# Criss-cross attention on 8 cores: the transposed lines of a row group spread between its projections

### What is the reference?

```python
B, C, H, W = (4, 512, 128, 128)       # CQ = C // 8
q = einsum('oc,bchw->bohw', Wq, x) + bq
k = einsum('oc,bchw->bohw', Wk, x) + bk
v = einsum('oc,bchw->bohw', Wv, x) + bv
energy_H = einsum('bchw,bciw->bhwi', q, k)     # masked to -inf on its diagonal
energy_W = einsum('bchw,bchj->bhwj', q, k)
attn = softmax(concatenate([energy_H, energy_W], axis=-1), axis=-1)
attn_H, attn_W = attn[..., :h], attn[..., h:]
out = einsum('bciw,bhwi->bchw', v, attn_H) + einsum('bchj,bhwj->bchw', v, attn_W)
return gamma[0] * out + x
```

### Which lines change?

In a step of TensorE the first transposed line of group g + 3 goes between its two projections, the second behind both, and the third, which odd groups alone have, stays where all of them were: between the exps' transposes and the energies. ScalarE copies the first line (when it is one of its own) ahead of pt_row, and its others behind it as before. VectorE's order stays.

```diff
@@ ScalarE
+            def turn_even(g, first=0, past=LINES):
+                for r in g.turned_lines()[first:past]:
+                    if g.turned(r) % 2 == 0:
+                        keep_turned(g, r)
...
+                if turn:
+                    turn_even(turn, 0, 1)
                 if weigh:
                     pt_high(weigh)
-                for r in turn.turned_lines() if turn else ():
-                    if turn.turned(r) % 2 == 0:
-                        keep_turned(turn, r)
+                if turn:
+                    turn_even(turn, 1)
@@ TensorE
+            def turn_x(g, first=0, past=LINES):
+                for r in g.turned_lines()[first:past]:
+                    transpose_x(g, r)
...
                 if project:
                     project_other(project)
+                    turn_x(project, 0, 1)
                     project_own(project)
+                    turn_x(project, 1, 2)
                 if weigh:
                     transpose_exps(weigh)
                 if project:
-                    for r in project.turned_lines():
-                        transpose_x(project, r)
+                    turn_x(project, 2)
                 if energy:
                     energies(energy)
```

### What does the profiler show before the change?

How to read it: one execution, slowest core, us unless ns; L and a number is a source line. 1 busy time by engine, 2 the same in 40 slices (tenths; PEclk the granted TensorE clock), 3 DMA queues, 4 the chain that set the end, 5 groups by cost and what they waited for, 6 DMA issues and landing times.

```text
span 516.5 us, 10814 instructions; the slowest of 8 cores (514.2 to 516.5 us)
## 1 busy us (share of the span) xinstructions
PE 485.8 (94%) x3074; PEld 367.3 (71%) x3074; DVE 312.5 (60%) x621; ACT 195.2 (38%) x557; POOL 219.9 (43%) x268
## 2 busy tenths in 40 slices
PE   2999999999999999975999999999999999999996
PEld 1766666666666666634888878888888888887884
DVE  0255555444545555556767686767776777768672
ACT  0434343433334333462444244424442444234420
POOL 1222221222222222254744755475656665566560
PEclk9999999999999999996999999999999999999999
DMA  7999999999999998966465586557755775568222
GB/s 190 317 333 338 288 300 288 296 289 293 287 315 287 297 296 254 322 197 162 164 167 166 157 246 185 157 168 226 206 156 177 196 206 174 181 175 237 91 83 81
DMA packets 26767, 115.53 MB, mean 224 GB/s; under 512 B 3262, under 2 KB 3262, under 8 KB 16606
## 3 DMA queue, kind: packets, MB, share of 16 engines
q1 hardware_dynamic: 26710, 114.83, 74.1%
HBM read 81.20 MB, written 33.55 MB: 222 GB/s over the span
## 4 chain that ended last, share of the span: by engine, by line
PE 90%; ACT 3%; DVE 3%; issue 2%; DMA 2%; SPq 0%; ACTq 0%; DVEq 0%
PE ps_y L806 12%; PE ps_y L917 11%; PE ps_y L919 11%; PE ps_y L918 11%; PE ps_z L865 11%; PE ps_t L907 6%; PE ps_y L799 6%; PE ps_t L873 6%; PE ps_p L851 3%; PE ps_z L890 3%; PE ps_z L892 3%; PE ps_z L891 3%; PE ps_e L835 2%; PE ps_e L830 2%; DMA tiles<-x_rows 2%
## 5 line engine op out<-in xcount | busy, mean ns | idle before, releaser
L431 POOL TENSOR_TENSOR x_lo<-tiles,x_hi 128x512 fp32r<-128x512 f32 x64 | 82.6, 1294 | 105.4 <-ACT x_hi L518 105.3
L425 POOL COPY qk_own<-qk_row 64x128 f32<-64x128 f32 x128 | 51.5, 402 | 172.4 <-DVE qk_row L594 159.6
L917 PE MATMUL ps_y<-wv_hi,t_hi 128*128 128x512 f32 x256 | 105.9, 414 | 0.0
L919 PE MATMUL ps_y<-wv_hi,t_lo 128*128 128x512 f32 x256 | 100.4, 392 | 0.0
L918 PE MATMUL ps_y<-wv_lo,t_hi 128*128 128x512 f32 x256 | 99.8, 390 | 0.0
L525 ACT ACTIVATE t_hi<-ps_t 128x512 fp32r<-128x512 f32 x64 | 38.1, 595 | 148.8 <-PE ps_t L907 148.7
L671 DVE COPY x_turned<-ps_t 128x512 f32<-128x512 f32 x40 | 27.7, 691 | 107.8 <-PE ps_t L873 107.8
L437 POOL TENSOR_TENSOR xb<-tiles,gbv 128x512 f32<-128x512 f32 x64 | 82.6, 1292 | 1.2 <-DVE ost L706 1.2
L706 DVE SCALAR_TENSOR_TENSOR ost<-ps_y,scale,xb 128x512 f32<-128x512 f32 x64 | 48.0, 750 | 45.0 <-PE ps_y L919 43.7
L806 PE MATMUL ps_y<-tiles,wqk 128*128 128x256 f32 x256 | 65.6, 400 | 0.0
L676 DVE TENSOR_TENSOR t_lo<-ps_t,t_hi 128x512 fp32r<-128x512 f32 x64 | 44.1, 689 | 26.8 <-ACT t_hi L525 26.6
(11 more groups left out here) (65 smaller groups left out, 712.0 us busy)
## 6 DMA issues: line engine op xcount, KB each, us to landing
tiles<-x_rows SPq DMA_DIRECT2D x31, 1024.0 KB, 10.3
row_sums<-ost SPq DMA_DIRECT2D x64, 256.0 KB, 8.0
tiles<-x_cols SPq DMA_DIRECT2D x16, 1024.0 KB, 9.4
tiles<-row_sums SPq DMA_DIRECT2D x15, 1024.0 KB, 8.3
out<-ost SPq DMA_DIRECT2D x15, 1024.0 KB, 6.1
x_lines_in<-x_lines SPq DMA_DIRECT2D x16, 512.0 KB, 9.2
x_lines_in<-x_lines SPq DMA_DIRECT2D x16, 256.0 KB, 8.8
tiles<-x_rows SPq DMA_DIRECT2D x4, 256.0 KB, 8.0
```

The source lines that it names most:

```text
L425: nc.gpsimd.tensor_copy(own[half_rows(odd), g.n * PAIRS + pair], new[half_rows(pair), odd]).then_inc(own_ok, 1)
L431: nc.gpsimd.tensor_tensor(x_lo[:, r, :], x_col(c, r), f32(x_hi[:, r, :]), ALU.subtract).then_inc(xcl_ok, 1)
L917: nc.tensor.matmul(bank, t_hi[:, r, l], wv_hi[:, ck, :], start=ck == 0, stop=False)
L919: last = nc.tensor.matmul(bank, t_lo[:, r, l], wv_hi[:, ck, :], start=False, stop=ck == CK - 1)
```

### What were the times without the change?

| what | value |
|---|---|
| time before, median of 3 runs | 517.36 us (516.89 to 518.79) |
| time of the profiled execution | 518.06 us |
| its span, slowest core (all: 514.2 to 516.5) | 516.5 us |
| TensorE busy | 485.8 us (94%) |
| VectorE busy | 312.5 us (60%) |
| ScalarE busy | 195.2 us (38%) |
| GpSimd busy | 219.9 us (43%) |
| from 180 to 220 us: TensorE busy, granted clock, DMA share | 38.51 of 40 us, 1.00, 0.96 |

### Faster or slower?

Slower: a run takes 0.74% more time than it did.

| what | before | after |
|---|---|---|
| time, median | 517.39 us (6 runs, 516.89 to 518.79) | 521.32 us (6 runs, 520.41 to 522.50) |
| ratio | | 1.0074, 95% interval 1.0055 to 1.0093 |
| spans of the eight cores in the profiled execution | 514.2 to 516.5 us | 517.8 to 520.7 us |
| TensorE's granted clock, mean of each core | 0.988 to 0.993 | 0.990 to 0.992 |

The kernel got 3.9 us slower: the way that was forecast and inside the stated range, at its low end, but less than half of the 9 us.

The account below looks back on a forecast made before the run. TensorE was taken to set the row stage's pace, waiting only for evictions. Fifteen two-line groups losing 0.85 us and fifteen three-line groups gaining 0.23 us gave 12.8 - 3.4 = +9 on 517.4: 526 us, range 520.5 to 529.

Parts of the forecast that it names:

- the 9 us: Row stage, fifteen groups of each kind: net slowdown of 12.8 - 3.4 = +9 us, giving about 526 us.
- The main cause: Row energies wait for ScalarE's copy to pt_row: 0.85 us new in two-line groups, 0.37 us open in three-line groups.
- The prediction's 1.07 us: Row stage: energies can't start before 1.07 us after the exps' transposes start, against 0.22 us for unhindered work.
- what it set against it: Unhindered 0.22 us in two-line groups; in three-line groups one remaining line of 0.48 us and a removed wait of about 0.60.
- What the change removes: Three-line groups: the third line's wait for the first line's PSUM bank, 0.54 to 0.65 us, vanishes.
- The failed step: TensorE, row stage: an unhindered pair of lines takes 0.96 us, start-to-start of the pair and the energies behind it.
- all three terms: Per group: removed third-line wait about 0.60 us; new copy wait 0.85 us with two lines, 0.37 us with three.
- The count: Fifteen groups of each kind have both projections and exps: 15 x 0.85 - 15 x 0.23.
- That the transfers don't set the pace: Row stage, 20 to 228 us: TensorE waits for no transfer, only for evictions.
- That ScalarE and VectorE are idle when the first line comes: Row stage: both engines are idle when the first line arrives, so nothing else moves much.
- The rival: Copy of pt_row released sooner or its wait absorbed; removed waits of 9 us count fully: about 509 us; faster, chance 0.06.

### Why the direction was right and the size wrong

**The main cause, and it was foreseen.** A step is TensorE's round for one row group, and transposes two lines of x or three. After the change TensorE has too little left to do between the transposes of the exps and the row energies. The energies reuse the PSUM bank of these transposes, and can only start when ScalarE has copied it out: 0.53 us until the copy starts, 0.38 us of copy, 0.15 us until TensorE is released, 1.06 us in all. Before, two transposed lines filled this time in the steps that have two, and now nothing does: such a step went from 6.15 to 6.89 us. Three runs show it. With the copy done twice, 0.28 us longer, both kinds of step grew by 0.27 to 0.28 us. With the change kept in the three-line steps alone the kernel took 511.6 us. With only the first line moved, so that one or two lines remain as cover, it took 509.2 us. The kernel before takes 517.4 and the changed one 521.3 us. The prediction's 1.07 us for this wait held; what it set against it did not.

**What the change removes.** The third line of a three-line step used to wait until the bank of the first was emptied. This wait did vanish, as forecast, but it was mis-sized: I took a pair of unhindered lines as 0.96 us and so the wait as 0.54 to 0.65 us. A pair takes 0.87 to 0.88 us when work of its own shape follows (measured with both lines put behind the own projection). The third line started 1.50 and 1.61 us after the pair, so the wait was 1.50 - 0.87 = 0.63 and 1.61 - 0.87 = 0.74 us.

**The failed step.** The 0.96 us was read from the start of the pair to the start of the energies. It holds about 0.10 us that is no line: TensorE goes there from matmuls over 128*128 of the array to ones over 64*64, and the first weight load of the new shape doesn't start ahead of its matmul. TensorE's weight loads after the change show the difference: the load for the first line, the first of its shape, starts at 146.02 us together with its matmul, 0.17 us behind the end of the load before it, while the next one starts at 146.40 for a matmul at 146.51 and the one behind that at 148.03 for 148.24. Whether the load itself or something ahead of it costs the time, these rows don't separate.

```profile
146.02 0.42 PEld L879 LDWEIGHTS ps_t<-ident,tiles 128*128 128x128 f32 x4 [0.17 <-issue]
146.40 1.60 PEld L812 LDWEIGHTS ps_y<-tiles,wqk 128*128 128x128 f32 x8
148.03 0.57 PEld L879 LDWEIGHTS ps_t<-ident,tiles 128*128 128x128 f32 x4
```

The same error sits in all three terms. In two-line steps I compared 1.07 us of waiting with an unhindered 0.22 us; with the energies in a bank of their own they started 0.31 to 0.32 us behind the exps' transposes, so the cost was 1.06 - 0.32 = 0.74 us, not 0.85. In three-line steps I took the line that stays as 0.48 us, half of the 0.96; the exps' transposes, the line and the change of shape take 0.22 + 0.44 + 0.10 = 0.76 us, which leaves 0.30 us open, not 0.37. With a removed wait of 0.69 us in the mean for my 0.60 the gain is 0.39 us; another 0.05 us comes from the new order, where a line stands at the change of shape instead of the own projection, which takes 1.73 us for 1.83, and the line pays 0.05 us for it. That makes the measured 0.44, where I had 0.23.

**The count.** I took 15 steps of each kind, those with both projections and exps. The fifteenth with two lines lies in the start, before the first row sums, and grew like the others, from 4.42 to 5.07 us. But the step ahead of it, a sixteenth with three lines, has no exps and wasn't in my count; it lost its wait without gaining one and fell from 5.23 to 4.59 us. The two cancel, and 14 and 15 steps remain: +12.8 - 3.4 = +9 became 14 x 0.74 - 15 x 0.44 = 10.4 - 6.6 = +3.8 us. Of the 5.5 us between them (9.3 and 3.8), 15 x 0.21 = 3.2 us is the gain of three-line steps taken too small, 15 x 0.11 = 1.7 us the cost in two-line steps taken too large, and the rest this count. The net is a difference of two large terms, and errors of 0.1 and 0.2 us a step, all to the same side, more than halved it.

**What held.** That the transfers don't set the pace: the faster variants wait for no tile either, though the DMA engines are busy for 0.98 of the time from 100 to 200 us before and 0.99 in the variant of 509.2 us. That ScalarE and VectorE are idle when the first line comes: ahead of its copy ScalarE had been idle for 1.91 to 2.00 us and VectorE for about 0.7 us, in the four steps looked at, and ScalarE for 1.79 us ahead of the copy to pt_row. The rival, that the wait for the copy might hardly show and the change end at 509 us, fell: the wait shows in every step, 13.7 us in 30 times.

**What I had not seen of the wait.** It has a second taker. With the energies of the two-line steps in another bank the kernel took 516.7 us, not the expected 511: the row sums behind the energies read the copied tile, and waited 0.41 us for it in their turn. Moving the energies to another bank alone gives back a third of the two-line loss, 0.25 of 0.74 us a step.

Two statements of the Trainium skill bear on this. Its page "TensorEngine Tiling (Array Packing)", section "Key Properties", says that changing the tiling mode drains TensorE. The rows agree that such a change costs time: about 0.10 us ahead of the energies and 0.05 to 0.10 us ahead of the first full-size matmul. Its page "PSUM — Partial Sum Buffer", section "PSUM bank collisions raise a hardware error", has it that two engines must be kept from touching one bank at the same time within a quadrant of partitions, even at different addresses; so other columns of the same bank are no way out here. No run here tried that.

### What carries over to other kernels?

Work that stands between a producer and its consumer on an in-order engine is cover, whether it was put there for that or not. Before moving it, write down what latency it hides (here 1.06 us from transpose through copy to release) and what each piece covers (0.44 us a line), and look at every kind of step by itself; here moving one of the pieces gives 509.2 us, moving two 521.3. When a gain is the difference of two terms of like size, read each "unhindered" time from a place where the same kind of work follows, since a change of shape hides in a start-to-start time.

### What did the runs show that I had not expected?

- The cost of a change of matmul shape depends on what comes first in the new shape: behind the 128*64 projection the own projection takes 1.83 us where it takes 1.73 behind a line, and a transposed line 0.49 where it takes 0.44 behind the own projection.
- Two ScalarE copies from one bank, each of 0.38 us, start 0.28 us apart when nothing is between them (146.78 and 147.06), so doubling a copy costs less than its length.
- Taking the energies out of the shared bank moved the wait more than it removed it: 0.68 us ahead of the energies became 0.41 us ahead of the row sums.
